# Channels on partitions for y and x1, and VectorE's 32x32 turns for x and the result

**Profiler page.** The page is one execution under the profiler, slowest core; times in us unless marked ns, Lnnn a source line. Parts: engine busy times, 40 slices in busy tenths (PEclk is TensorE's granted clock), DMA queues, the critical chain, the costliest instruction groups (busy, mean ns, idle before and its releaser), DMA issues.

```text
span 310.9 us, 4981 instructions
## 1 busy us (share of the span) xinstructions
PE 294.6 (95%) x1931; PEld 228.2 (73%) x1931; DVE 213.0 (69%) x361; ACT 124.4 (40%) x243; POOL 167.7 (54%) x141
## 2 busy tenths in 40 slices
PE   3699999999999999999999999999999999999991
PEld 2675456597778787878887787878787778878881
DVE  0325202077768697988787878889796958686796
ACT  3565416256352433343535344252424243535300
POOL 4000000379655656675848576666758585747540
PEclk9999999999999999999999999999999999999997
DMA  6999999991152715334351917061433744433033
GB/s 159 340 381 390 385 401 384 395 365 42 28 122 95 270 36 173 133 130 149 111 187 43 375 58 272 34 235 71 156 148 138 284 148 171 158 138 152 2 157 114
DMA packets 19660, 58.52 MB, mean 188 GB/s; under 512 B 2536, under 2 KB 11836, under 8 KB 15668
## 3 DMA queue, kind: packets, MB, share of 16 engines
q1 hardware_dynamic: 18640, 57.86, 52.0%
q10 hardware_dynamic: 996, 0.34, 0.7%
HBM read 40.99 MB, written 16.81 MB: 186 GB/s over the span
## 4 chain that ended last, share of the span: by engine, by line
PE 75%; DMA 10%; DVE 8%; issue 2%; POOL 2%; SPq 1%; ACT 0%; DVEq 0%; POOLq 0%
PE y_ps L884 14%; PE y_ps L886 13%; PE y_ps L885 13%; PE xt_ps L808 9%; DMA dec<-in_L_cond_W_dec_dram 5%; PE h_ps L827 4%; PE y_ps L768 3%; PE xt_ps L836 3%; DMA x_in<-in_L_cond_weight_dram 3%; DMA x_in<-in_x_dram 3%; DVE xm_lo L493 2%; PE r_ps L849 2%; PE h_ps L849 2%; DVE y L520 2%; PE xt_ps L884 1%
## 5 line engine op out<-in xcount | busy, mean ns | idle before, releaser
L708 POOL TENSOR_TENSOR x<-x,y 128x512 f32<-128x512 f32 x52 | 67.7, 1305 | 53.5 <-DVE y L526 53.5
L884 PE MATMUL y_ps<-w_hi,xm_hi 128*128 128x512 f32 x224 | 91.3, 408 | 0.4 <-DVE xm_lo L493 0.4
L886 PE MATMUL y_ps<-w_hi,xm_lo 128*128 128x512 f32 x224 | 88.5, 395 | 0.0
L885 PE MATMUL y_ps<-w_lo,xm_hi 128*128 128x512 f32 x224 | 88.4, 395 | 0.0
L701 POOL TENSOR_TENSOR y<-y,bias_all 128x512 f32<-128x512 f32 x52 | 68.1, 1314 | 20.5 <-DVE y L520 20.5
L526 DVE TENSOR_SCALAR y<-y 128x512 f32<-128x512 f32 x52 | 43.1, 835 | 28.1 <-POOL y L701 28.0
L355 ACT ACTIVATE xt<-xt_ps 128x512 f32<-128x512 f32 x60 | 31.7, 604 | 73.1 <-PE xt_ps L808 73.1
L493 DVE SCALAR_TENSOR_TENSOR xm_lo<-xt_ps,tab_all,xm_hi 128x512 fp32r<-128x512 f32 x64 | 43.8, 744 | 20.4 <-ACT xm_hi L372 19.1
L884 PEld LDWEIGHTS y_ps<-w_hi,xm_hi 128*128 128x128 f32 x224 | 42.1, 188 | 12.4 <-issue 2.8
L886 PEld LDWEIGHTS y_ps<-w_hi,xm_lo 128*128 128x128 f32 x224 | 42.0, 188 | 10.3
L885 PEld LDWEIGHTS y_ps<-w_lo,xm_hi 128*128 128x128 f32 x224 | 42.2, 189 | 8.9
(11 more groups left out here) (131 smaller groups left out, 306.1 us busy)
## 6 DMA issues: line engine op xcount, KB each, us to landing
x_in<-in_x_dram SPq DMA_DIRECT2D x15, 1024.0 KB, 7.3
dec<-in_L_cond_W_dec_dram SPq DMA_DIRECT2D x14, 1020.0 KB, 14.8
out_dram<-x SPq DMA_DIRECT2D x13, 1024.0 KB, 4.8
d_all<-d_dram SPq DMA_DIRECT2D x16, 256.0 KB, 3.2
dec<-in_L_cond_W_dec_dram SPq DMA_DIRECT2D x2, 540.0 KB, 12.5
x_in<-in_L_cond_weight_dram SPq DMA_DIRECT2D x1, 1024.0 KB, 8.8
x<-in_x_dram SPq DMA_DIRECT2D x1, 1024.0 KB, 12.2
dec<-in_x_dram SPq DMA_DIRECT2D x1, 1024.0 KB, 6.5
```

What stands on the lines that cost most here:

```text
L708: eng.tensor_tensor(x1[half][:, t, :], x1[half][:, t, :], y[:, t, :], ALU.add).then_inc(out_ready, 1)
L884: eng.matmul(bank, xm_hi[half][:, c, toks], w_hi[:, c, :], start=c == 0, stop=False)
L885: eng.matmul(bank, xm_hi[half][:, c, toks], w_lo[:, c, :], start=False, stop=False)
L886: last = eng.matmul(bank, xm_lo[half][:, c, toks], w_hi[:, c, :], start=False, stop=c == CT - 1)
```

**Old kernel.**

| what | value |
|---|---|
| time, median of 3 runs | 312.53 us (312.49 to 313.14) |
| the profiled execution's own time | 312.65 us |
| its span in the profile | 310.9 us |
| busy: TensorE matmul, VectorE, ScalarE, GpSimd | 294.6, 213.0, 124.4, 167.7 us |
| granted clock of TensorE, mean | 0.993 |

**Task.**

```python
# x (16, 512, 512), cond (16, 256), K = 30, all float32
U = (cond @ W_dec + b_dec).reshape(16, 513, 30)     # the decoder, 15.8 MB of weights
h = x @ U[:, :-1] + U[:, -1:]                       # (16, 512, 30)
x1 = x + h @ V                                      # first layer, of rank 30
s = cond @ (affine_w / 16).T + affine_b             # (16, 512)
d = rsqrt(sum((weight * s)**2, over inputs) + 1e-8) # (16, 512)
y = clip(((x1 * s) @ weight.T) * d + bias, -256, 256)
out = x1 + y
```

**Modification.** Channels are on partitions now for x1 and y. `d` and `bias` are columns, and ScalarE applies both in one activation that reads y from PSUM. x is loaded in runs of 128 channels of one token (512 B) and VectorE turns it in blocks of 32x32 (`turn_x`) in SBUF; ScalarE copies it to PSUM, where `h V` is added once (`add_rank`), and keeps x1 from there. VectorE clips y, GpSimd adds x1, VectorE turns the sum back (`turn_z`), and it is stored in runs of 512 B. TensorE's 16 turns and its second set of products of rank 96 are gone. The weight is turned by VectorE as well. In the late tiles the same layout holds; their h products and stacks are made in the steps of sequences 2 and 7, and their tiles follow in steps 3 to 6 and 8 to 11.

The core of the diff:

```diff
-        x_v = x.rearrange("b (p t) c -> b p t c", p=P)
-        out_v = out.rearrange("b (p t) c -> b p t c", p=P)
+        x_v = x.rearrange("b (n r) (a k) -> b a r n k", r=Q, a=QUADS)
+        out_v = out.rearrange("b (n r) (a k) -> b a r n k", r=Q, a=QUADS)
...
         @block.scalar
-            def keep_xt(b, tiles=range(CT)):
-                for c in tiles:
-                    eng.wait_ge(xt_done, CT * b + c + 1)
-                    eng.activation(xt_at(b, c), xt_ps[:, c, :], ACT.Identity).then_inc(xt_kept, 1)
+            def copy_xt(b, c0):
+                eng.wait_ge(xt_turned, CT * b + c0 + 2)
+                if b > EARLY:
+                    eng.wait_ge(xm_lo_done, CT * (b - 1) + c0 + 2)
+                eng.activation(xt_ps[:, c0:c0 + 2, :], xt[b % 2][:, c0:c0 + 2, :], ACT.Identity).then_inc(xt_copied, 2)
+            def split_x1(b, c0):
+                eng.activation(x1t[b % 2][:, c0:c0 + 2, :], xt_ps[:, c0:c0 + 2, :], ACT.Identity).then_inc(x1_kept, 2)
+                for c in range(c0, c0 + 2):
+                    eng.activation(xm_hi[b % 2][:, c, :], xt_ps[:, c, :], ACT.Identity,
+                                   scale=s_tab[:, c, b:b + 1]).then_inc(xm_hi_done, 1)
+            def scale_y(b, t):
+                if n >= 1:
+                    eng.wait_ge(z_turned, NT * (n - 1) + t + 1)
+                eng.wait_ge(y_done, NT * n + t + 1)
+                eng.activation(y[:, t, :], y_ps[t % 2][:, :], ACT.Identity, bias=cols[:, CT + t:CT + t + 1],
+                               scale=d_tab[:, t, b:b + 1]).then_inc(y_scaled, 1)
...
         @block.vector
-            def make_x1(b, t):
-                eng.tensor_tensor(x1[half][:, t, :], rank_ps[t % 2][:, :], x_in[half][:, t, :], ALU.add)
-            def scale_y(b, t):
-                eng.tensor_tensor(y[:, t, :], y_ps[t % 2][:, :], d_all[half][:, :], ALU.mult)
+            def turn_x(b, c):
+                eng.transpose(to[:, c, :].rearrange("p (n r) -> p n r", r=Q), x_blocks[b % 2][:, :, c * Q:(c + 1) * Q])\
+                    .then_inc(xt_turned, 1)
+            def turn_z(b, t):
+                eng.wait_ge(z_ready, NT * n + t + 1)
+                eng.transpose(z_blocks[b % 2][:, :, t * Q:(t + 1) * Q], y[:, t, :].rearrange("p (n r) -> p n r", r=Q))\
+                    .then_inc(z_turned, 1)
             def step(b, last=False):
+                i = tile_in(b)
+                if b + 2 < B:
+                    turn_x(b + 2, 0)
+                    turn_x(b + 2, 1)
+                if b > EARLY:
+                    clip(b - 1, 3)
+                if b + 2 < B:
+                    turn_x(b + 2, 2)
+                    turn_x(b + 2, 3)
+                if tile_in(b - 1) is not None:
+                    turn_late_z(tile_in(b - 1))
+                if b > EARLY:
+                    turn_z(b - 1, 2)
+                if not last:
+                    split_x1(b + 1, 0)
+                clip(b, 0)
+                if not last:
+                    if i is not None:
+                        add_late_y(i)
+                    split_x1(b + 1, 1)
+                if b > EARLY:
+                    turn_z(b - 1, 3)
+                if not last:
+                    split_x1(b + 1, 2)
+                    if i is not None:
+                        clip_late_y(i)
+                    split_x1(b + 1, 3)
+                    if i is not None:
+                        add_late_x(i)
+                clip(b, 1)
+                turn_z(b, 0)
+                if stack_in(b) is not None:
+                    e = stack_in(b)
+                    stack(e, r_ps, late_stack[e], late_hi_done, late_stacked, e)
+                if not last:
+                    clip(b, 2)
+                turn_z(b, 1)
+                if b + 2 < B:
+                    stack_h(b + 2)
...
         @block.gpsimd
-            def add_bias(b, t):
-                eng.tensor_tensor(y[:, t, :], y[:, t, :], bias_all[:, :], ALU.add).then_inc(biased, 1)
-            def finish(b, t):
-                eng.tensor_tensor(x1[half][:, t, :], x1[half][:, t, :], y[:, t, :], ALU.add).then_inc(out_ready, 1)
+            def add_x1(b, t):
+                eng.tensor_tensor(y[:, t, :], y[:, t, :], x1t[b % 2][:, t, :], ALU.add).then_inc(z_ready, 1)
...
         @block.tensor
-            def transpose_x(b, source=None):
-                for c in range(CT):
-                    for t in range(TT):
-                        last = eng.matmul(xt_ps[:, c, t * P:(t + 1) * P],
-                                          (source or x_in[b % 2])[:, t, c * P:(c + 1) * P],
-                                          ident[:, :], is_transpose=True, start=t == 0, stop=False,
-                                          skip_group_check=True)
-            def rank_tile(b, t):
-                eng.matmul(rank_ps[t % 2][:, :], h_stack[0:RANKS, t * P:(t + 1) * P], v_stat[0:RANKS, :], start=True,
-                           stop=True).then_inc(rank_done, 1)
             def step(b, last=False):
-                main_tile(b, 0, in_tile_0)
-                if not last:
-                    transpose_x(b + 1)
-                main_tile(b, 1, in_tile_1)
-                main_tile(b, 2, in_tile_2)
-                if not last:
-                    add_rank(b + 1)
-                    rank_tile(b + 1, 0)
-                    rank_tile(b + 1, 1)
-                    main_tile(b, 3)
+                i, e = tile_in(b), stack_in(b)
+                tile(b, 0)
+                if not last:
+                    add_rank(b + 1)
+                if e is not None:
+                    late_h(e)
+                if i is not None:
+                    rank_late_y(i)
+                tile(b, 1)
+                if i is not None:
+                    rank_late_x(i)
+                tile(b, 2)
+                if b + 2 < B:
+                    next_h(b + 2)
+                if not last:
+                    tile(b, 3)
+                    return
```

More of the change, by code:

```diff
@@ L38, in build @@
     GAIN = 1.0 / MU ** 0.5
-    TILE_COLS = P * K
     CHUNKS = 8
-    CHUNK = (P // CHUNKS + 1) * K
-    CHUNK_ENDS = [min(q * CHUNK, TILE_COLS) for q in range(CHUNKS + 1)]
+    CHUNK = P // CHUNKS * K
     DEC_BUFS = 3
@@ L46, in build @@
     U_BANKS = -(-K // KB)
[L47 to L53, removed]
     EARLY = 2
-    LATE_FIRST = 3
-    VA_RANKS = (slice(0, RANKS), slice(RANKS, 4 * GR))
-    LATE = [(b, t) for b in range(EARLY) for t in range(NT)]
+    LATE = [(e, t) for e in range(EARLY) for t in range(NT)]
+    STACK_STEPS = [EARLY + e * (NT + 1) for e in range(EARLY)]
+    TILE_STEPS = [STACK_STEPS[e] + 1 + t for e, t in LATE]
+    HALVES = (slice(0, S // 2), slice(S // 2, S))
+    END_OPS = 3
     ctx = ExitStack()
@@ L229, in _ @@
-            eng.dma_start(weight_rows[:, :, :], weight.rearrange("(t p) c -> p t c", p=P))\
-                .then_inc(weight_loaded, 16)
-            eng.dma_start(first_x[:, :, :], x_v[0]).then_inc(x_loaded[0], 16)
+            for a in range(QUADS):
+                eng.dma_start(affine_rows[quads[a], :, :], affine_v[a]).then_inc(affine_loaded, 16)
+            for a in range(QUADS):
+                eng.dma_start(w_blocks[quads[a], :, :], w_v[a]).then_inc(weight_loaded, 16)
+            eng.wait_ge(affine_loaded, 16 * QUADS)
@@ L232, in _ @@
+            load_x(0)
             for q in range(CHUNKS):
-                if q == 5:
-                    eng.dma_start(x_in[1][:, :, :], x_v[1]).then_inc(x_loaded[1], 16)
                 load_dec(q)
[L236 to L244, removed]
@@ L256, in _ @@
[L256 to L264, removed]
+                if q == 2:
+                    load_x(1)
+            for b in range(EARLY, EARLY + 4):
+                eng.wait_ge(xt_turned, CT * (b - 1))
+                load_x(b)
@@ new lines, in store, with store_late, step @@
+            def store(b):
+                eng.wait_ge(z_turned, NT * (b - EARLY + 1))
+                for a in range(QUADS):
+                    eng.dma_start(out_v[b][a], z_blocks[b % 2][quads[a], :, :]).then_inc(out_stored[b % 2], 16)
+            def store_late(e):
+                eng.wait_ge(late_z_turned, NT * (e + 1))
+                for a in range(QUADS):
+                    eng.dma_start(out_v[e][a], late_z[quads[a], :, :]).then_inc(late_stored, 16)
+            def step(b, last=False):
+                if b + 4 < B:
+                    eng.wait_ge(xt_turned, CT * (b + 3))
+                    load_x(b + 4)
+                if b > EARLY:
+                    store(b - 1)
+                for e in range(EARLY):
+                    if b - 2 == TILE_STEPS[NT * e + NT - 1]:
+                        store_late(e)
+                if last:
+                    for n in range(2):
+                        part = slice(n * TB // 2, (n + 1) * TB // 2)
+                        eng.wait_ge(end_step, END_OPS * (n + 2))
+                        for a in range(QUADS):
+                            eng.dma_start(out_v[b][a][:, part, :], z_blocks[b % 2][quads[a], part, :])\
```

(192 more changed lines are left out.)

875 lines of the change are left out of this document (359 added, 516 removed).

**Outcome.** New time over old: 0.948, so faster.

The changed kernel takes 296.57 us (median of 4 runs, 294.9 to 297.52) against 312.63 us: 0.948 of the time before, whose median is now of four runs (95% interval 0.943 to 0.952), so 16.1 us less. The forecast was 286 us.

What follows compares the result with a forecast made beforehand. TensorE was taken to bound the kernel: 312.5 - 33 = 279 us; VectorE's excess in eight steps with a late tile added 6, giving 285. The forecast was 286 us, range 276 to 300.

Steps and rivals of the forecast that it cites:

- TensorE bound the steps: In steps 2 to 14, dropping x's turns and four rank-96 products saves 2.7 us each, 35 in all; early h products return 2.
- VectorE close behind: VectorE's steps take 12.4 us with gaps, 14.9 with a late tile against TensorE's 14.2; eight such steps cost 6 us more.
- A turn was taken at 0.6 us: Eight VectorE turns a step, shown by no row, at 0.6 us each; at 1.3 us the kernel would end at 335 us.
- a clip was taken at 0.65 us: Four VectorE clips a step at about 0.65 us, since GpSimd, whose adds stretch clips from 0.42 to 1.50, is half as busy.
- ScalarE's new work: In each step, about 12 us of new work on ScalarE fits beside TensorE.
- counted the start as unchanged: Before the steps, the start loses TensorE's turns but has 512 B runs and bare stack and split; net change zero.
- short runs and a bare stack: In the start, loads in runs of 512 B and the first step's uncovered stack and split, set against saved turns; unpriced.

**Why the prediction was right in the steps and wrong in the start.**

The main cause of the measured outcome is TensorE's work: 16 turns of x and four products of rank 96 left every step, 2.7 us each, and TensorE is what bounds the steps. With that work put back into the changed kernel the time rose from 296.6 to 326.4 us, and a plain step (one without a late tile) from 13.17 to 15.83.

Step by step:

- The forecast had TensorE bound the steps, with 2.7 us less in each and 33 us in sum. Right in the mechanism: a plain step went from 16.03 to 13.17 us, TensorE busy throughout, before and after. But 13.8 us were forecast for it, because the 16.5 us from which the forecast started were a step with a late tile; from 16.03 the same sum gives 13.3. Of the 2.86 us gained the two removed pieces of work are 2.66, by the kernel that has them back.
- It had VectorE close behind, for a cost of 6 us in the eight steps with a late tile. Right, and near in size: TensorE waited 5.5 us in total for VectorE's late scale of y. Such steps were forecast at 14.9 us and took 14.2 to 15.4, 14.7 in the mean; the longest of them also has VectorE waiting for a store. A turn was taken at 0.6 us, and turns follow each other at that distance; a clip was taken at 0.65 us and took 0.57 in the mean. VectorE was busy for 11.3 to 11.7 us in a plain step and 13.6 in the mean in one with a late tile, where 11.8 and 14.3 were forecast without gaps. Together the steps gained 28.5 us, where 27 were forecast.
- It had ScalarE's new work, about 12 us a step, fit beside TensorE's. Right: it was 10.9 to 11.2 us in most steps and 13.1 in the first of each four with a late tile.
- It counted the start as unchanged: what it saves in turns it would pay in short runs and a bare stack. This step failed. It put the sum at nothing without a price for either side, and the steps began 11.6 us later. That is more than all of the miss: 286 + 11.6 is 297.6, and 296.6 was measured, as the steps gained 1.5 us more than forecast. (The forecast's terms add up to 285; for the last microsecond of its 286 it has none.)

The later start has two parts. 8.0 us lie before the last product of the decoder, which ended at 70.0 us instead of 62.0. The forecast named x and the weight in runs of 512 B, and that was the wrong property. With long runs and the same 32 partitions to a transfer the kernel took 298.8 us and the loads still moved at 182 to 268 GB/s. With all 128 partitions in each transfer of the weight and of x of the first four sequences it took 288.1 us with runs of 2 KB and 289.2 us with runs of 512 B, and the last decoder product ended at 61.8 and 63.8 us. Cutting a load of 1 MB into four transfers by partitions, which the 32x32 turns asked for, took up to half of its rate, and in the start, where the DMA engines are never idle, that is time on the path. In the kernel with 128 partitions and runs of 2 KB the load that the last decoder product waits for was issued 1.7 us earlier (50.98 instead of 52.68), landed after 9.81 us instead of 15.48, and the product took 1.01 us instead of 1.83 at half the clock: together 8.2 us. The affine weight kept its 32 partitions there, so it isn't needed for the 8.0 us. Which of the widened loads gave how much was not taken apart; x of sequence 2 is among them, which in the changed kernel was issued at 54.1 us, while that last load was still in flight. In a plain step the same cut costs nothing that shows, as TensorE was busy for all 13.17 us. No kernel had transfers over 128 partitions in all steps.

The DMA view of the two kernels over the start, GB/s in slices of 1.8 us from the span's start, before and after; read slices 6 to 9 and 19 to 21:

```profile
GB/s 5 218 115 222 437 337 295 306 350 381 382 386 385 390 382 398 391 388 385 384 384 387 412 407 393 394 382 389 386 378 369 388 408 393 416 360 394 350 314 94
```

```profile
GB/s 5 199 218 246 218 208 225 236 218 334 382 386 381 388 381 382 385 272 178 229 222 356 384 380 359 341 388 398 382 385 384 384 384 384 372 194 189 158 227 247
```

The other 3.6 us lie between the last decoder product and tile 0 of sequence 2. In the old order an early tile ran on TensorE while stack and copy of the first h were made; in the new order TensorE waits for them, 2.9 us. After that wait the granted clock was 0.50 for 6.5 us, as the stretches of the changed kernel show (from and to in us, its length, busy us of PE, PEld, DVE, ACT and POOL, granted clock, DMA share, GB/s):

```profile
22.00:30.00 8.00, 8.00 (x34) 4.91 (x35) 3.91 (x10) 3.35 (x5) 0.00 (x0) 0.50 1.06 383
...
66.00:68.00 2.00, 0.00 (x0) 0.00 (x0) 0.00 (x0) 0.00 (x0) 0.00 (x0) 0.50 1.10 167
68.00:70.00 2.00, 1.80 (x9) 0.24 (x9) 0.00 (x0) 0.00 (x0) 0.00 (x0) 0.50 0.89 213
...
72.00:75.00 3.00, 2.45 (x11) 1.69 (x9) 2.49 (x4) 1.19 (x3) 0.41 (x1) 1.00 0.53 105
...
85.50:92.00 6.50, 6.42 (x42) 4.67 (x43) 2.82 (x4) 5.08 (x9) 0.00 (x0) 0.50 0.72 142
```

In the timeline the rank and h products behind the wait take 2.05 and 1.94 us, and a matmul of 128x512 starts at 0.80 us and comes back to 0.40 only at 92.15:

```profile
85.58 2.05 PE L794 MATMUL xt_ps<-h_stack,v_stat 96*128 96x512 f32 x4 [2.90 <-DVE h_stack L494]
...
87.56 1.94 PE L771 MATMUL h_ps<-dec,u_all 128*32 128x128 f32 x32
...
89.43 0.80 PE L823 MATMUL y_ps<-xm_hi,w_hi 128*128 128x512 f32 x1
...
92.15 0.40 PE L823 MATMUL y_ps<-xm_hi,w_hi 128*128 128x512 f32 x1
```

The late decoder chunk went with the same: TensorE stood for 4.5 us before it, and its product took 1.83 us at a clock of 0.50, and 1.01 at full clock where the load came in time. With the first h product moved ahead of the last early tile, the kernel took 294.5 us, 2.0 less, and the products ran at full speed, with TensorE's waits there at up to 1.6 us and the clock at 1.00. Between the last decoder product and tile 0 of sequence 2 that gave back some 1.4 of the 3.6 us; the rest stays open.

The first of the stretches above is a third one at half the clock. It went from about 20.5 to 30.5 us, with TensorE busy all the while, after a wait of 1.4 us at 17.7 us; the kernel before had 1.00 there. TensorE's work in it lies on the chain that leads to the issue of the last load at 52.68 us. What it cost was not tested.

The forecast range of 276 to 300 held the time. That was luck as far as the start goes: the range was wide enough for a term of 11.6 us that had been set to zero.

**What to carry to other kernels.**

When a new layout cuts one load into several by partitions, price the load again: see what rate such transfers reach, and whether the stretch is one in which the DMA engines are never idle. Where they had idle time (here in the plain steps, with a DMA share of 0.31) no cost showed; where they had none (here in the start) it went into the time. When a step's time is read off a row, look whether that step holds work that others don't. And when an order of work changes, look for the last tile that used to cover a short serial chain on the other engines; here a bare wait of 2.9 us cost itself and the slower clock after it.

**What was not expected of the hardware.**

- Four transfers of 256 KB in one queue, each to another 32 partitions, together covering all 128, moved at 180 to 270 GB/s; the same bytes in four transfers over all 128 partitions, from the sixth or seventh slice on, mostly at 330 to 400, with packets of 512 B as well as of 2 KB.
- A turn of 128x512 float32 in 32x32 blocks on VectorE costs 0.6 us from one to the next, as much as a pass over PSUM of the same size (in the kernel before, such passes of 0.68 us started at 211.91, 212.50 and 213.10 us), and it did so beside GpSimd's adds (the records lay between 666 and 712 ns for x). One clip a step beside them still took 1.17 to 1.19 us, where others took 0.42.
- TensorE's granted clock was 0.50 from 66 to 71.5 us, in and after a wait of 4.5 us, and again from 85.5 to 92 us, right after a wait of 2.9 us; at 72 to 75 it was back at 1.00. It was also 0.50 from about 20.5 to 30.5 us, in which TensorE was busy throughout; the wait before that was 1.4 us.
